# Fetching W ahead of x, adding its identity behind the diffusion, and opening programs of their own

## What was changed

SyncE fetches the weights of a batch ahead of all four chunks of the next x. VectorE adds the identity to W behind the last `diffuse` and the first layer-norm tile, not ahead of them. GpSimd's `left_and_right` and `rest_x2` issue one operation of 1024 elements a partition where there were two of 512. GpSimd and ScalarE get programs of their own for the first stage, in which the steps of a chunk follow each other.

```diff
             def load(n, q):
                 load_rows(n)
-                load_x(n + 1, 0)
-                load_x(n + 1, 1)
                 load_linear(n)
                 load_scale(n, q)
-                load_x(n + 1, 2)
-                load_x(n + 1, 3)
+                for c in range(NC):
+                    load_x(n + 1, c)
...
             def left_and_right(m, c):
-                for j in range(2):
-                    ins = pool.tensor_tensor(xd[:, c % 2, j, :], xn[:, c, j, 0:D], xn[:, c, j, 2:D + 2], ALU.add)
-                ins.then_inc(pool_a, 1)
+                pool.tensor_tensor(xd[:, c % 2, :, :], xn[:, c, :, 0:D], xn[:, c, :, 2:D + 2],
+                                   ALU.add).then_inc(pool_a, 1)
...
             def rest_x2(n, q, k):
-                for h in range(2):
-                    ins = pool.tensor_tensor(x2l[q][:, k, half(h)], x2f[:, k % 2, half(h)],
-                                             x2h[q][:, k, half(h)].bitcast(F32), ALU.subtract)
-                ins.then_inc(x2l_ready, 1)
+                pool.tensor_tensor(x2l[q][:, k, :], x2f[:, k % 2, :], x2h[q][:, k, :].bitcast(F32),
+                                   ALU.subtract).then_inc(x2l_ready, 1)
 
             def program(b, n, m, q):                      # GpSimd
+                if n is None and b is None:
+                    for c in range(NC):
+                        add_below(m, c)
+                        left_and_right(m, c)
+                    return
...
             def program(b, n, m, q):                      # ScalarE
+                if n is None and b is None:
+                    for c in range(NC):
+                        reflect(m, c)
+                        scale_rows(m, c)
+                        if c > 0:
+                            keep_x1t(m, 1 - q, c - 1)
+                        centre(m, c)
+                    hidden(m, 0)
+                    keep_x1t(m, 1 - q, 3)
+                    round_up(m, 1 - q)
+                    hidden(m, 1)
+                    round_bias(m, 1 - q)
+                    return
...
                 if m is not None:                         # VectorE
-                    add_identity(m)
                     times_x(m, 3)
                     diffuse(m, 1 - q, 3)
                     take_mask(m)
...
                     moments(n, 0)
                     subtract_mean(n, q, 0)
                 if m is not None:
+                    add_identity(m)
                     mask_scores(m, 0)
                     mask_scores(m, 1)
```

## The program it belongs to

```python
x = x + zX*lap_x(x) + zY*lap_y(x) + zR*x*(1 - x)          # L0: diffusion, reflected edges
s = tanh(x @ W1 + b1) @ v                                  # L1: one score per row
p = softmax(where(mask[j, l], s[l], -1e30))                # prefix, postfix or all but j
x = x + (p @ x) / count(mask)
x = x + x @ W[subject].T + b[subject]                      # L2: W is 512 x 512
z = relu(x @ Wd[profile] + bd[profile])                    # L3: 512 -> 128
y = x + z @ Wu[profile] + bu[profile]                      #     128 -> 512
x = x + layernorm(y) * g[profile] + b[profile]
```

## Baseline

| | before |
|---|---|
| time, median of 3 | 701.68 us |
| profiled execution, its own time | 700.6 us |
| span of the profile | 699.0 us |
| TensorE busy | 561.9 us (80%) |
| VectorE busy | 455.8 us (65%) |
| GpSimd busy | 356.4 us (51%) |
| ScalarE busy | 319.8 us (46%) |
| TensorE clock granted, mean | 0.949 |
| DMA, mean over the span | 142 GB/s |

### Profiler output for the unedited kernel

How to read it: one execution, slowest core, us unless ns; L and a number is a source line. 1 busy time by engine, 2 the same in 40 slices (tenths; PEclk the granted TensorE clock), 3 DMA queues, 4 the chain that set the end, 5 groups by cost and what they waited for, 6 DMA issues and landing times.

```text
span 699.0 us, 10466 instructions
## 1 busy us (share of the span) xinstructions
PE 561.9 (80%) x2928; PEld 446.8 (64%) x2928; DVE 455.8 (65%) x1149; ACT 319.8 (46%) x545; POOL 356.4 (51%) x351
## 2 busy tenths in 40 slices
PE   0057668999759995899949997599958999999893
PEld 0035645788539873688727885388736887688672
DVE  2184687679636993579926796369945699756432
ACT  0244346355614573155723557145742557444331
POOL 4543291369506691087803695057920878018332
PEclk9999889999979998899979999799997999999998
DMA  7977027385666478283782857646692827333465
GB/s 224 244 205 172 0 79 237 91 168 153 173 188 110 103 186 235 79 154 90 194 250 49 166 144 179 188 79 132 164 238 95 170 70 160 67 62 76 83 118 116
DMA packets 63096, 99.42 MB, mean 142 GB/s; under 512 B 11304, under 2 KB 15912, under 8 KB 63056
## 3 DMA queue, kind: packets, MB, share of 16 engines
q0 software_dynamic: 18560, 33.57, 29.9%
q1 hardware_dynamic: 35280, 48.64, 21.9%
q10 hardware_dynamic: 9216, 16.78, 6.6%
HBM read 65.42 MB, written 33.55 MB: 142 GB/s over the span
## 4 chain that ended last, share of the span: by engine, by line
PE 51%; DVE 16%; DMA 10%; SPq 8%; issue 7%; POOL 4%; ACT 2%; POOLq 0%; DVEq 0%; ACTq 0%
PE y L566 22%; DMA bd_col<-in_L_cond_down_b 8%; PE front_ps L667 6%; PE front_ps L589 5%; SPq L331 5%; DVE x L1083 4%; PE front_ps L612 4%; DVE xd L1076 3%; PE front_ps L578 2%; DVE xu L1069 2%; DMA xn<-in_x 2%; DVE x2f L1211 2%; PE y L710 2%; PE front_ps L597 2%; POOL x2l L494 2%
## 5 line engine op out<-in xcount | busy, mean ns | idle before, releaser
L475 POOL TENSOR_TENSOR norm<-norm 128x1 f32<-128x1 f32 x64 | 59.9, 935 | 235.3 <-DVE norm L1235 235.3
L494 POOL TENSOR_TENSOR x2l<-x2f,x2h 128x512 fp32r<-128x512 f32 x64 | 96.5, 1559 | 41.2 <-DVE x2f L1211 34.8
L578 PE MATMUL front_ps<-ident,x 128*128 128x128 f32 x256 | 40.7, 311 | 95.4 <-DVE x L1083 95.4
L566 PE MATMUL y<-wth,x2h 128*128 128x512 f32 x256 | 100.8, 394 | 10.1 <-DVE wtl L1177 10.1
L578 PEld LDWEIGHTS front_ps<-ident,x 128*128 128x128 f32 x256 | 34.8, 161 | 105.2 <-DVE x L1083 65.8
L566 PE MATMUL y<-wth,x2l 128*128 128x512 f32 x256 | 100.7, 393 | 0.0
L566 PE MATMUL y<-wtl,x2h 128*128 128x512 f32 x256 | 100.5, 393 | 0.0
L458 POOL TENSOR_TENSOR xd<-xn 128x512 f32<-128x512 f32 x64 | 93.0, 1669 | 9.8 <-DVE x L1083 5.5
L482 POOL DMA_DIRECT2D out<-o_sb x64 | 77.8, 1262 | 21.1 <-ACT o_sb L898 15.4
L1227 DVE BATCH_NORM_STATS2 stats<-y 128x6 f32<-128x512 f32 x64 | 44.3, 693 | 54.9 <-PE y L566 54.9
L1211 DVE SCALAR_TENSOR_TENSOR x2f<-alb,small,front_ps 128x128 f32<-128x128 f32 x256 | 70.8, 341 | 1.8 <-POOL x2l L494 0.5
(11 more groups left out here) (120 smaller groups left out, 1137.1 us busy)
## 6 DMA issues: line engine op xcount, KB each, us to landing
xn<-in_x SPq DMA_DIRECT2D x32, 512.0 KB, 5.7
out<-x ACTq DMA_DIRECT2D x64, 256.0 KB, 4.2
out<-o_sb POOLq DMA_DIRECT2D x64, 256.0 KB, 5.7
xu<-in_x SPq DMA_DIRECT2D x24, 512.0 KB, 4.4
xu<-in_x POOLq DMA_DIRECT2D x24, 512.0 KB, 8.2
wn<-in_L_cond_weight SPq DMA_DIRECT2D x8, 1024.0 KB, 6.5
xu<-in_x SPq DMA_DIRECT2D x8, 256.0 KB
wd<-in_L_cond_down_w SPq DMA_DIRECT2D x8, 256.0 KB, 10.5
```

The costliest lines, as they stand in the source:

```text
L475: pool.tensor_tensor(rstd[:, r:r + 1], ve[:, r:r + 1], minus_half[:, :], ALU.pow).then_inc(rstd_ready, 1)
L494: ins = pool.tensor_tensor(x2l[q][:, k, half(h)], x2f[:, k % 2, half(h)], x2h[q][:, k, half(h)].bitcast(F32), ALU.subtract)
L566: ins = mm(dst, lhs, rhs, start=first and q == 0, stop=last and q == len(parts) - 1, skip_group_check=True)
L578: ins = pe.transpose(pair[:, k * 2 * P + j * P:k * 2 * P + (j + 1) * P], x1[q][:, k, 2 * c + j, :], ident[:, :])
```

## Forecast, written ahead of the run

The prediction took TensorE to bound the kernel, idling mainly in one gap a stage behind VectorE's wait for weights. It summed 701.7 - 53 (gap) - 8 (clock) - 9 (opening) - 1 (merged operations) = 631, plus 2: 633 us, range 621 to 649.

## Timing with the edit

New time over old: 0.9181, so faster.

The changed kernel takes 642.89 us (median of 4 runs, 642.5 to 645.16) against 700.95 us for the kernel before on the same chip (4 runs, 698.75 to 702.43): a ratio of 0.9181, interval 0.9147 to 0.9214. The forecast was 633 us in 621 to 649, so the direction and the range held and the time is 10 us above the likeliest one.

A forecast was written before the change was run, and what follows sets the result against it.

The forecast's parts named there:

- a wait on VectorE that stood in front of the last diffusion: Six stages: additions to W wait for bd_col ahead of the last diffusion; moving them removes about 53 us of TensorE gap.
- The clock behind the gap: TensorE's transposes and next four matmuls behind the gap: slow granted clock, 1.5 us a stage, 8 us in all.
- nine microseconds for the opening: Opening: GpSimd sums the first rows without waiting for the last x; ends near 42 against 51.7 us, 9 us less.
- the sum of the prediction: Opening, from x landing near 24.2 us: accumulating DMA about 12 us, scaling, around step, centre, two VectorE passes; ends near 42.
- Merged operations of GpSimd: GpSimd's operations merged: gives nearly nothing, 1 us.
- The strongest rival: Six stages: x(n+1) fetched some 12 us later stalls ScalarE's reflect, 72 us back, 710 us with contention; slower 0.03.
- The 2 us set aside for new gaps: Whole kernel: 2 us added to the forecast for DMA contention and gaps that come up.

## Review

### Why the prediction was right, and where it was 10 us off

**The main cause: a wait on VectorE that stood in front of the last diffusion.** The prediction said that VectorE stood some 10 us in front of the additions to W until the last of the weights had landed, with the last diffusion and TensorE's transposes behind it, and that the gap would go. It did. VectorE's 53.6 us of waiting for the weights are gone, TensorE's idle time in front of the transposes fell from 95.4 to 39.9 us (what is left is all in the opening), and an ordinary middle stage fell from about 81.5 to 69.2 us. Moving the additions behind the diffusion alone, with the weights fetched as late as before, gives 647.5 us of 702.5; fetching them first alone gives 648.2; with both, and all else of the change but the merged operations, it is 647.9. The wait could be taken away at either end. Moving the additions works because nothing needs the sum for another 12 us (before, the diffusion was done at 363.6 us and the product of W and Wd, which reads the sum first, began at 375.2): VectorE then idles up to 3.1 us for the same transfer, before scores that come no earlier.

**The clock behind the gap.** The prediction added 1.5 us a stage for it. The granted clock was 0.50 in the window behind the gap, after TensorE had idled 10.3 us, that is the lower of its two levels, 1.2 GHz; now it is 1.00. From the start of the eight transposes to the end of the four matmuls behind them TensorE takes 2.0 us (327.71 to 329.74) where it took 3.7 (363.61 to 367.28). Before, then after:

```profile
363.61 1.97 PE L578 MATMUL front_ps<-ident,x 128*128 128x128 f32 x8 [10.26 <-DVE x L1083]
...
366.65 0.63 PE L566 MATMUL y<-wuh,zl 128*128 128x512 f32 x1
...
375.20 3.82 PE L612 MATMUL front_ps<-wd,wn 128*128 128x128 f32 x32
```

```profile
329.34 0.40 PE L566 MATMUL y<-wuh,zl 128*128 128x512 f32 x1
```

```profile
327.00:331.00 4.00, 3.82 (x17) 2.11 (x16) 2.79 (x9) 2.47 (x4) 0.00 (x0) 1.00 1.08 305
```

That is 1.6 us a stage, in five stages: of the six gaps, 52.5 us in all, the first was 1.6 us long and the clock stayed at 1.00 behind it. So the 53 us of gap and the 8 us of clock were sized right. An ordinary stage gained 12.2 to 12.4 us: 10.1 to 10.4 of gap, 1.6 of clock, and 0.4 to 0.5 from the merged operations of GpSimd. The first with a long gap gained 10.0, as no slow clock stood ahead of it, and the last, which had the slow clock alone, 2.4.

**A step that failed: nine microseconds for the opening.** The prediction let GpSimd sum the rows of the first chunk without waiting for the last, and had the last diffusion end near 42 us and not 51.7, 9 us sooner. It ended at 50.5. The opening programs alone, put into the kernel before, changed nothing (702.1 against 702.5 us, ratio 0.9966 to 1.0024). The step took it that the fourth chunk's accumulating DMA would still start when its data came, near 24 us. It starts at 33.7, as the changed kernel's timeline shows:

```profile
28.62 1.02 ACT L791 ACTIVATE x1t<-front_ps 128x1024 f32<-128x1024 f32 x1 [4.60 <-PE front_ps L578]
29.54 1.23 ACT L808 ACTIVATE xd<-xn,cur 128x1024 f32<-128x1024 f32 x1
30.67 0.20 ACT L791 ACTIVATE xn<-xn 128x4 f32<-128x4 f32 x1
...
30.95 2.82 POOL L455 TENSOR_TENSOR xd<-xn 128x1024 f32<-128x1024 f32 x1 [4.39 <-ACT xn L791]
33.73 3.48 POOL L441 DMA_DIRECT2D xu<-in_x  x4
...
44.27 1.15 ACT L802 ACTIVATE xu<-xu,cur 128x1024 f32<-128x1024 f32 x1 [5.10 <-DMA xu<-in_x]
...
49.30 1.23 DVE L1096 TENSOR_TENSOR x<-xd,xu 128x1024 f32<-128x1024 f32 x1
```

In the new programs of GpSimd and ScalarE the chunks follow each other strictly. ScalarE waits 4.60 us for TensorE's transposes of the chunk before, then does the centre, and only then mirrors the edges of the next chunk (30.67), for which GpSimd has waited 4.39 us; GpSimd issues the last chunk's DMA behind that sum. It was issued at 24.45 us before, right when the data came. From 33.7 us on the sum of the prediction holds: the DMA has landed at 44.3, 10.5 us later, and the last diffusion ends 6.3 us behind that. So the first diffusion comes earlier, but a chunk takes 8.3 us instead of 5.4, and the two cancel but for 1.2 us.

**The term that was missing: 10 us for two jumps of the loop.** The prediction counted all stages alike, with nothing for a jump. The two in which the engines jump back to the head of the loop gained 7.4 and 7.2 us and not 12.2: they take 74.7 and 74.6 us against 69.1 for their neighbours. With the loop written out all are 69.0 to 69.8 us and the kernel takes 633.0 us, 10 us less. VectorE stood 3.9 us at each jump, waiting for nothing that the profile shows, and began to stand while x came in at some 400 GB/s; with the last chunk of x held back it began to stand with the transfers done, and stood 1.65 and 2.18 us. Behind the long stand TensorE waited 2.4 us and its granted clock fell (0.60 from 269 to 273 us). So this is a wait that the change made longer: before, it was 1.56 and 1.37 us with quiet queues, since the last x had arrived before the jump, and TensorE had work; without the gap x arrives in just these microseconds, whichever way the gap was removed (3.3 to 4.1 us in four kernels). The code of the loop comes through DMA (the profile has two queues of kind "instruction", 40 packets in all, and 47 with the loop written out). The Trainium skill, page Runtime: NRT & Kernel Launch, section Instruction fetch mechanics, states that a taken branch out of the fetched pages forces a DMA fetch of its target before execution goes on; the traces agree, with no idle time at this place when there is no jump, and add that the stand grows from some 1.5 to some 4 us when the queues are full. That the packets of the code queue behind those of x fits this, but is not shown: their own waiting was not measured.

**Merged operations of GpSimd, mis-sized.** The prediction gave them 1 us. With the halves put back the changed kernel takes 647.9 us and not 642.9; by the ratios to the kernel before (0.9231 and 0.9181, whose intervals overlap by a little) that is 3.5 us. The operation of 1024 elements takes 2.36 us (sums) and 2.84 us (rests) where two of 512 took 2.91 and 3.02 together (93.0 and 96.5 us in 32 pairs), and some of that lies on the path: 0.4 to 0.5 us in an ordinary stage. In the stage behind the opening the halves cost 3.1 us more, 1.7 of them through a lower clock of TensorE, and VectorE waits 2.0 us there for GpSimd's sum, which it does not when they are merged.

**The strongest rival, x arriving too late for ScalarE's mirror step, did not come.** The prediction put a kernel at 710 us if that step stalled ScalarE in every stage. The last x is issued at 330.4 us; GpSimd issues the first accumulating DMA on it at 341.95 us and ScalarE mirrors at 350.6 us, and the lists of waits of ScalarE and TensorE between 100 and 600 us have no wait for a transfer of x. Holding the last chunk back until TensorE was done with the product of W and Wd did make the stages without a jump 1.7 to 3.1 us longer: the slack is small.

In all: between the last diffusion of the first batch and that of the eighth the kernel gained 56.4 us, where the prediction had 61 for gap and clock and 1 for the merged operations. The jumps took 10 us out of that, the merged operations gave 2 to 3 us more than was counted, and some 2 us are not assigned; of the 9 us of the opening 8 did not come. The 2 us set aside for new gaps were too little. So the gap and its clock, the larger part of the gain, were forecast as they came; that the total fell in the range owes something to luck, since two other steps were off by 8 and by 10 us and the merged operations made up for some of it.

### What to carry to other kernels

When an engine works in a fixed order, look at what stands behind each wait as well as at the wait: an operation whose result is wanted 12 us later must not stand in front of one whose result is wanted now. Here moving the consumer did as much as bringing the data earlier (647.5 and 648.2 us). And when stages become shorter, the transfers of the next one move onto other events: a stage that holds the jump of a loop should be looked at by itself, since the stand at the jump was some 1.5 us with quiet DMA queues and some 4 us with full ones. And a program of its own for the opening gained nothing here, because the DMA that ends the opening was issued behind the work of earlier chunks.

### What the runs showed of the hardware that was not expected

A jump back of the loop costs VectorE 1.4 to 1.6 us with quiet DMA queues, 3.3 to 4.1 us with queues at 400 GB/s and more when it begins, and nothing when the loop is written out, with the queues as full.

VectorE's addition of two SBUF tiles takes 1.23 us by itself and 2.80 us when it begins while GpSimd's sum runs, as in the opening of the changed kernel:

```profile
22.44 1.23 DVE L1089 TENSOR_TENSOR xd<-xd,xn 128x1024 f32<-128x1024 f32 x1 [1.31 <-ACT xd L808]
22.60 2.82 POOL L455 TENSOR_TENSOR xd<-xn 128x1024 f32<-128x1024 f32 x1 [7.74 <-ACT xn L791]
...
23.70 2.80 DVE L1096 TENSOR_TENSOR x<-xd,xu 128x1024 f32<-128x1024 f32 x1
```

The Trainium skill, page GPSIMD Engine Reference, section Specifications, says that GpSimd's SBUF interfaces are shared with VectorE, with contention for VectorE instructions of two SBUF inputs. The trace agrees: the addition that begins at 23.70 us takes 1.6 us longer than alone, and ends 1.1 us behind GpSimd's sum. The one that began at 22.44 us, ahead of the sum, kept its length, and the sum beside it took 2.82 us where one with no addition beside it takes 1.88 us (at 351.42 us).
